# Row maxima of two softmax attentions: plain reductions over merged tiles, and another order of the steps

## The chip, the cores and the metric

One program runs on all 8 cores of a Trainium2 chip. The time is the device time of the slowest core, in microseconds (us). PE is TensorE, DVE VectorE, ACT ScalarE, POOL GpSimd and SP SyncE, from whose queue the DMAs named here are issued.

## The reference

The program is a small eight-part network: a state-space layer, several expert layers, retention layers, and three attentions. Two of the attentions matter here. Each works on one batch of 1024 tokens with 16 heads of 8 numbers, on each core. The first (stage a4) lets a query see all keys up to the end of its own page of 32 tokens, the second (stage a6) all keys up to itself:

```
allowed = pages[None, :] <= pages[:, None]                        # first
scores = where(allowed, einsum('bqhd,bkhd->bhqk', q, k) * scale, min)
causal = tril(ones((seq_len, seq_len)))                           # second
scores = where(causal, einsum('bhqd,bhkd->bhqk', Q, K) / sqrt(d_k), -inf)
attn = softmax(scores) ; out = attn @ v
```

## The kernel before

Both attentions run `attention_stage` (L1271), one after the other, with other layers between them. The 16 heads are four groups of four (`HG`), and the 1024 queries two halves of 512. A **step** is one group and one half of the queries. A half-0 step ("small") sees keys 0 to 511; a half-1 step ("large") sees all 1024. `STEPS` (L909) lists the eight steps: (0,0) (0,1) (1,0) (1,1) (2,0) (2,1) (3,1) (3,0). Each step has these parts:

- **Row scores** (`row`, PE L1373; units of `row_units`, L913). Queries stand on the 128 partitions, keys along the row, and one matmul writes one unit to a bank of the ring of three (banks 4 to 6). A small step has 16 units: four heads times widths 512, 384, 256 and 128. A large step has 32: the same 16 on the upper keys, and 16 units of 512 on the lower keys.
- **Row maxima** (DVE). A lower unit is reduced by a plain `tensor_reduce` (L1463) into `low_max`. A unit that ends at the diagonal goes through `tensor_tensor_reduce` (L1469), which adds `wide_mask` (zeros, then the 128 by 128 mask, made by POOL at L1340 and L1341) and takes the least of the negated scores; its starting value is `low_max` for upper units. It is recorded as a custom instruction and one that reads the accumulator.
- **Links** (`link`, L1474 to L1486): four short DVE operations split the 16 maxima of each query into three bfloat16 parts. **Turn** (`turn`): PE transposes them (L1379), DVE copies them (L1493), SP sends them by three DMAs (L1321) into three rows of the query operand `q_buf`.
- **Key scores** (`key`, PE L1394): keys on the partitions, queries along the row, all 128 contraction rows, so that the maxima are subtracted in the matmul. In the second attention each tile on the diagonal gets a further matmul (L1397) that adds the causal mask, 128 in all. In the first the page mask sits in rows 72 to 103 of both operands, which the row scores contract over too (`MAX_ROW` is 125).
- **Exponentials** (ACT L1437), two heads at a time, then **values** (PE L1410, four heads side by side, f32), a copy (ACT L1444), **finish** (PE transposes L1418, DVE L1499 and L1502).

`attention_order()` (L932) writes one order by hand from a list of costs: at each point PE takes a row unit, a turn, a key pair, a values group or a finish, whichever can start first; ties within 50 ns go by rank, which is `dve - ROWS_FIRST` for rows and `act` for keys. Links stand between the first row units of the next step, the turn after its fifth. All engines walk this order. PE is strictly in that order, so that a matmul that waits holds back all behind it.

The operands of groups 0, 1 and 2 have a buffer each (`BUFS` is 3). Group 3 takes the buffer of group 0: SP loads it after the maxima of step 3 (`n == 3`, twelve DMAs, L1050 and L1052), once the keys of steps 0 and 1 are done; the first row unit of a group waits for both halves (`ops.wait`). The second half of group 0 is loaded at the start of the stage.

Of the kernel before, what the change touches and what calls it, by code (L numbers as in the profile page):

```python
# [12 lines left out]
BF16 = mybir.dt.bfloat16  # L13
ALU = mybir.AluOpType
# [3 lines left out]
P = 128  # L18
# [904 lines left out]


ROW_UNITS = [row_units(half) for half in range(2)]
KEY_TILES = [key_tiles(half) for half in range(2)]
ROWS_BEFORE = [sum(len(ROW_UNITS[half]) for _, half in STEPS[:n]) for n in range(len(STEPS) + 1)]
TILES_BEFORE = [sum(len(KEY_TILES[half]) for _, half in STEPS[:n]) for n in range(len(STEPS) + 1)]
MASKED_BEFORE = [HALF_TILES * n for n in range(len(STEPS) + 1)]


def attention_order():  # L932
# [4 lines left out]
    for n, (_, half) in enumerate(STEPS):  # L937
        units = [("row", n, u) for u in range(len(ROW_UNITS[half]))]
# [12 lines left out]
    while row_items or key_items or values or ends:  # L951
# [27 lines left out]
        if what == "row":  # L979
            step, n, u = row_items.pop(0)  # L980
            out.append((step, n, u))
            if step == "turn":
                pe += 60
                dve = max(dve, pe + DELAY) + 280
                rows_set[n] = dve + 2500
            else:
                i, _, lo = ROW_UNITS[STEPS[n][1]][u]
                w = min(GRP, (i + 1) * P - lo)
                pe += w * 0.42 + 40
                dve = max(dve, pe + DELAY) + w * 1.05 + 120  # L990
# [279 lines left out]

def attention_stage(c, name, ops, v, o, v_buf, weights, sums_t, small_bf, junk, wide_mask, mask, key_mask):  # L1271

# [8 lines left out]
    recip = [c.small[:, 64 + N * i:64 + N * (i + 1)].rearrange("p (j h) -> p j h", h=HG) for i in range(2)]  # L1281
    low_max = c.small[:, 96:96 + N]
    max_parts = [small_bf[:, PARTS * N * i:PARTS * N * (i + 1)] for i in range(2)]
# [5 lines left out]
    for what, n, u in order:  # L1289
        if what in ("row", "turn", "finish"):  # L1290
# [3 lines left out]
    names = ("key_scores row_scores max_ready exp_ready values_added half_copied sums_turned normalised "  # L1294
             "maxima_split maxima_turned maxima_copied rows_set_even rows_set_odd values_ready recip_ready mask_ready rows_cleared dve")
    with c.stage(name, names) as (block, sems):
        s_ks, s_rs, s_max, s_exp, s_pv, s_half, s_turn, s_norm, s_split, s_mt, s_mc, *s_rows, s_v, s_rec, s_mask, s_zero, s_dve = sems

        def row_number(n, u):
            return ROWS_BEFORE[n] + u  # L1300

        def tile_number(n, t):
# [9 lines left out]
        def _(sp):  # L1312
# [4 lines left out]
            for n, (g, half) in enumerate(STEPS):  # L1317
# [32 lines left out]
        def _(pe):  # L1350
            def bank_free(*item):
                bank, before = slot_of[item]
                if before is not None:
                    what, n, u = before
                    if what == "row":
                        pe.wait_ge(s_max, row_number(n, u) + 1)
                    elif what == "turn":
                        pe.wait_ge(s_mc, n + 1)
                    else:
                        pe.wait_ge(s_norm, n + 1)  # L1360
                return bank

            def row(n, u):
                g, half = STEPS[n]
                i, h, lo = ROW_UNITS[half][u]
# [62 lines left out]
        def _(act):  # L1428
# [16 lines left out]

            steps = {"key": key, "copy": copy}
            for what, n, u in order:
# [4 lines left out]
        def _(dve):  # L1452
            def row(n, u):
                i, h, lo = ROW_UNITS[STEPS[n][1]][u]
                w = min((i + 1) * P, lo + GRP) - lo
                bank, _ = slot_of["row", n, u]
                at = h * HALF_TILES + i % HALF_TILES
                if u == 0 and n >= 2:
                    dve.wait_ge(s_split, n - 1)
                dve.wait_ge(s_rs, row_number(n, u) + 1)  # L1460
                scores, low, dst = c.bank(bank)[:, 0:w], low_max[:, at:at + 1], neg_max[n % 2][:, at:at + 1]
                if i >= HALF_TILES and lo == 0:
                    nc.vector.tensor_reduce(low, scores, AX.X, ALU.max, negate=True).then_inc(s_max, 1)  # L1463
                else:
                    if n == 0 and u == 0:
                        dve.wait_ge(s_mask, 2)
# [1075 lines left out]
def run_sublayers(c):  # L2542
# [9 lines left out]
    def softmax_attention(k, n, make_inputs, dst, w, by_page, gate=None, bias=None):  # L2552
# [6 lines left out]
        small_bf = cv.take(3 * P // 2).bitcast(BF16)  # L2559
        junk, wide_mask = cv.take(GRP).bitcast(BF16).rearrange("p (a b) -> p a b", a=2), cv.take(GRP)  # L2560
        free = c.regions[0][:, REGIONS[0] - HG * SEQ:]
# [9 lines left out]
        weights = [x.rearrange("p (h t) -> p h t", h=HG) for x in room]  # L2571
        attention_stage(c, f"{n}_attn", ops, v, c.nb, v_buf, weights, sums_t, small_bf, junk, wide_mask, c.const["page_mask" if by_page else "causal_mask"], None if by_page else c.causal_bf)
        output_stage(c, f"{n}_out", c.nb, c.ht, w["wo"], dst, gate=gate, bias=bias)
# [280 lines left out]
```

## Time and profile before

| | us |
|---|---|
| median of three runs | 1244.93 |
| lowest and highest | 1243.87, 1303.67 |
| the profiled execution | 1236.82 |
| its span, slowest core (7) | 1235.1 |
| spans of the eight cores | 1220.0 to 1235.1 |

The span goes from the first to the last instruction of a core. Stretches are given in us from its start. The first attention's stage runs from 642.0 to 783.4, the second's from 949.8 to 1095.9.

### The profile page before, as it was taken

Reading aid. Unit: us, or ns where it says so; the run is one execution under the profiler, and the core shown is the slowest. Engines: PE = TensorE matmul, PEld = TensorE weight load, DVE = VectorE, ACT = ScalarE, POOL = GpSimd, SP = SyncE. Lnnn points to the kernel's source line nnn. Section 1 sums busy time; section 2 is a strip of 40 time slices with the busy share of each in tenths; the row PEclk is TensorE's granted clock in tenths of the full one; section 3 lists DMA queues with packets and bytes.
Section 4 is the critical chain, followed back from the end, with each engine's and each line's share of the span. In section 5 each row is a group of like instructions: output and inputs, shape, how many; then the busy total and the mean of one; then the engine's idle time right before and its main releaser. Section 6 shows DMA issues by size and latency. Waiting matters only on the chain. (4 is left out here: it accounts for less than half of the span.)

```text
span 1235.1 us, 15385 instructions; the slowest of 8 cores (1220.0 to 1235.1 us)
## 1 busy us (share of the span) xinstructions
PE 999.4 (81%) x5026; PEld 488.6 (40%) x5026; DVE 775.4 (63%) x2048; ACT 488.0 (40%) x713; POOL 330.1 (27%) x216
## 2 busy tenths in 40 slices
PE   2988887676668779878858999799994899977868
PEld 1323323223426443444522333467662234343336
DVE  3779879896677462625658895432135888626725
ACT  2663232231310433443321667543433265741343
POOL 0279897884000631520171000100014000021000
PEclk9767779998658989988966999999997799997878
DMA  3357686762400000001163110000006111001000
GB/s 83 111 171 204 159 201 169 216 169 74 169 1 12 26 1 0 1 1 49 52 193 80 48 30 2 9 1 1 1 2 221 45 42 31 2 2 52 2 1 5
DMA packets 26543, 81.46 MB, mean 66 GB/s; under 512 B 5705, under 2 KB 11337, under 8 KB 25625
## 3 DMA queue, kind: packets, MB, share of 16 engines
q1 hardware_dynamic: 25937, 80.15, 23.1%
q8 instruction: 40, 0.66, 0.2%
q10 hardware_dynamic: 528, 0.34, 0.1%
q14 instruction: 38, 0.31, 0.1%
HBM read 74.58 MB, written 3.93 MB: 64 GB/s over the span
## 5 line engine op out<-in xcount | busy, mean ns | idle before, releaser
L680 DVE TENSOR_TENSOR_SCAN scratch<-psum,scratch 128x1024 f32<-128x1024 f32 x62 | 140.6, 2281 | 7.8 <-POOL scratch L604 7.2
L559 ACT ACTIVATE psum<-weights,small 128x1024 f32<-128x1024 f32 x62 | 69.4, 1121 | 144.9 <-DVE scratch L680 144.9
L1437 ACT ACTIVATE scratch<-psum 128x1024 f32<-128x1024 f32 (+1 forms) x96 | 88.2, 954 | 92.9 <-PE psum L1394 62.8
L2347 DVE SCALAR_TENSOR_TENSOR x_stream<-psum,expert_weights,x_stream 128x128 f32<-128x128 f32 x192 | 54.1, 344 | 99.5 <-PE psum L2259 88.1
L2259 PEld LDWEIGHTS psum<-weights,scratch 128*128 128x128 f32 x832 | 102.8, 197 | 20.3 <-issue 14.2
L433 PE MATMUL psum<-products,constants 128*128 128x512 f32 x176 | 102.0, 721 | 8.4 <-DVE products L688 8.4
L2259 PE MATMUL psum<-weights,scratch 128*128 128x128 f32 x832 | 106.8, 283 | 1.3 <-DVE expert_weights L2180 0.5
L1373 PE MATMUL psum<-weights 125*128 125x512 bf16 (+3 forms) x192 | 64.0, 387 | 34.4 <-DMA weights<-q_parts 29.6
L2304 ACT ACTIVATE scratch<-psum,weights 128x512 f32<-128x512 f32 x80 | 55.2, 690 | 89.4 <-PE psum L2244 89.4
L1463 DVE TENSOR_REDUCE small<-psum 128x1 f32<-128x512 f32 x128 | 84.7, 685 | 8.8 <-PE psum L1373 7.2
L2244 PE MATMUL psum<-scratch,weights 128*128 128x512 f32 (+1 forms) x192 | 77.6, 553 | 3.9 <-ACTq L2290 2.2
L1469 DVE CUSTOM_DVE_ANT_0 scratch<-psum,scratch 128x512 bf16<-128x512 f32 (+3 forms) x128 | 56.6, 487 | 29.9 <-PE psum L1373 29.7
L604 POOL TENSOR_TENSOR scratch<-weights,normed 128x1024 f32<-128x1024 f32 x22 | 53.4, 2442 | 60.9 <-DMA normed<-bc_rows 57.7
L1469 DVE CUSTOM_DVE_ANT_0 scratch<-psum,scratch,small 128x512 bf16<-128x512 f32 (+3 forms) x128 | 67.1, 544 | 4.1 <-PE psum L1373 3.3
L433 PEld LDWEIGHTS psum<-products,constants 128*128 128x128 f32 x176 | 39.6, 231 | 61.9 <-issue 35.0
L419 PE MATMUL psum<-scratch,part_rows_bf 96*128 96x512 bf16 x88 | 30.9, 437 | 39.7 <-DVE products L688 39.7
L688 DVE TENSOR_TENSOR products<-scratch,psum 128x1024 f32<-128x1024 f32 x44 | 53.7, 1220 | 14.2 <-PE psum L419 11.5
L1373 PE MATMUL psum<-scratch 125*128 125x512 bf16 (+3 forms) x192 | 55.7, 358 | 3.3 <-DVE small L1469 1.7
L82 PE MATMUL psum<-own_mask_bf,constants_bf 128*128 128x512 bf16 (+1 forms) x169 | 44.0, 374 | 14.1 <-PEq L67 9.8
L1394 PE MATMUL psum<-weights 128*128 128x512 bf16 (+3 forms) x192 | 51.4, 354 | 3.6 <-DMA weights<-scratch 2.2
L1373 PEld LDWEIGHTS psum<-weights 125*128 125x128 bf16 x192 | 17.6, 102 | 87.0 <-DVE small L1469 31.8
L604 POOL TENSOR_TENSOR scratch<-scratch,normed 128x1024 f32<-128x1024 f32 x21 | 49.2, 2350 | 5.6 <-DVE scratch L680 2.8
(386 smaller groups left out, 1829.0 us busy)
## 6 DMA issues: line engine op xcount, KB each, us to landing
normed<-bc_rows SPq DMA_DIRECT2D x43, 512.0 KB, 5.4
normed_again<-bc_rows SPq DMA_DIRECT2D x31, 512.0 KB, 6.1
normed_t<-bc_rows SPq DMA_DIRECT2D x10, 512.0 KB, 8.1
weights<-in_retention SPq DMA_DIRECT2D x1, 5066.5 KB, 17.4
weights<-in_wide_experts SPq DMA_DIRECT2D x1, 4193.0 KB, 16.9
weights<-in_gated_layer SPq DMA_DIRECT2D x1, 3868.5 KB, 14.3
weights<-k_parts SPq DMA_DIRECT2D x24, 96.0 KB
weights<-q_parts SPq DMA_DIRECT2D x24, 96.0 KB
```

The costliest lines, as they stand in the source:

```text
L433: ins = nc.tensor.matmul(c.bank(SUM_BANK + g), c.ident, read[:, dve_before(m) % 2, g * GRP:(g + 1) * GRP], start=False, stop=m % NSTATE == ...
L559: nc.scalar.activation(decay(m), delta[b][:, k, :], ACT.Exp, scale=neg_a[:, k, n:n + 1]).then_inc(s_dec, 1)
L604: nc.gpsimd.tensor_tensor(inp[:, m % DEPTH, :], du[b][:, k, :], b_slots[m % B_SLOTS], ALU.mult).then_inc(s_inp, 1)
L680: nc.vector.tensor_tensor_scan(state[:, m % DEPTH, :], decay(m), inp[:, m % DEPTH, :], 0.0, ALU.mult, ALU.add).then_inc(s_st, 1)
L1373: nc.tensor.matmul(c.bank(bank)[:, 0:hi - lo], q_buf[g % BUFS][0:MAX_ROW, at:at + P], k_buf[g % BUFS][0:MAX_ROW, keys:keys + hi - lo], sta ...
L1437: nc.scalar.activation(room_of(n, t)[:, 2 * pair:2 * pair + 2, 0:w], c.psum[:, first:first + 2, 0:w], ACT.Exp, scale=SCORE_SCALE).then_inc ...
L1463: nc.vector.tensor_reduce(low, scores, AX.X, ALU.max, negate=True).then_inc(s_max, 1)
L1469: nc.vector.tensor_tensor_reduce(junk[:, row_number(n, u) % 2, 0:w], scores, wide_mask[:, GRP - w:GRP], -1.0, low if lo else 3.0e38, ALU.a ...
L2244: nc.tensor.matmul(bank_of((e * nf + q) % 4), w1(e, f), src, start=True, stop=True).then_inc(s_h, 1)
L2259: ins = nc.tensor.matmul(bank[:, t * P:(t + 1) * P], hid[:, slot(g, e), f, t * P:(t + 1) * P], w2(e, f), start=(f == 0 and not own), stop= ...
L2304: nc.scalar.activation(hid[:, slot(g, e), f, :], bank_of((e * nf + q) % 4), func, bias=b1(e, f)).then_inc(s_ra, 1)
L2347: ins = nc.vector.scalar_tensor_tensor(out=d, in0=bank[:, t * P:(t + 1) * P], scalar=c.cw_flat[:, bass.ds(g * TG * NE + t * NE + e, 1)], i ...
```

## The change

Row units become **jobs**. A lower job is as before. At the diagonal, widths 256 and 128 are written for two and four heads side by side into one bank, so that a small step has 11 jobs (4 of 512, 4 of 384, 2 of two heads by 256, 1 of four by 128) and a large step 27. Every job ends in one plain `tensor_reduce`, with one result for each head. DVE adds no mask: the first attention has it in the operands, in the second a further matmul (`ident_bf` by `causal_bf`, 128 columns) is added to each diagonal row tile, 128 in the stage. `low_max` has two buffers, and a new first link (`join`, large steps only) takes the lower of both minima. `LINKS` is 5. `wide_mask` and its two POOL operations go. The planner's costs are changed and `ROWS_FIRST` falls from 2000 to 500. The steps become (0,0) (0,1) (1,0) (1,1) (2,1) (3,1) (3,0) (2,0). The code for jobs "copied" and "paired" belongs to `COPIED_TILES`, which is empty.

```diff
-STEPS = [(g, half) for g in range(NGROUPS - 1) for half in (0, 1)] + [(NGROUPS - 1, 1), (NGROUPS - 1, 0)]
+STEPS = [(0, 0), (0, 1), (1, 0), (1, 1), (2, 1), (3, 1), (3, 0), (2, 0)]
...
-def row_units(half):
-
-    if half == 0:
-        return [(i, h, 0) for i in reversed(range(HALF_TILES)) for h in range(HG)]
-    return [(i, h + x, lo) for i in reversed(range(HALF_TILES, NTB)) for h in range(0, HG, 2) for lo in (0, GRP) for x in (0, 1)]
+COPIED_TILES = ()
+
+
+def row_jobs(half):
...
+    jobs = []
+    for i in reversed(range(half * HALF_TILES, (half + 1) * HALF_TILES)):
...
+        lo = half * GRP
+        w = (i + 1) * P - lo
+        together = 1 if w > GRP // 2 else GRP // w
+        top = [("top", i, tuple(range(h, h + together)), lo, w) for h in range(0, HG, together)]
+        below = [("below", i, (h,), 0, GRP) for h in range(HG)] if half else []
+        while top or below:
+            jobs += below[0:together] + top[0:1]
+            below, top = below[together:], top[1:]
+    return jobs
...
-                i, _, lo = ROW_UNITS[STEPS[n][1]][u]
-                w = min(GRP, (i + 1) * P - lo)
-                pe += w * 0.42 + 40
-                dve = max(dve, pe + DELAY) + w * 1.05 + 120
+                what, _, heads, _, w = ROW_JOBS[STEPS[n][1]][u]
+                pe += len(heads) * (w * 0.42 + 20)
...
+                dve = max(dve, pe + DELAY) + len(heads) * w * 1.05 + 70
...
-            pe += 2 * (w * 0.42 + 40)
+            pe += 2 * (w * 0.42 + 10)
...
-ROWS_FIRST = 2000
+ROWS_FIRST = 500
...
-LINKS = 4
+LINKS = 5
...
-                if n % 2 == 1 and n >= 3 and g - 1 + BUFS < NGROUPS:
-                    sp.wait_ge(s_ks, 2 * TILES_BEFORE[n - 1])
+                if n == 3:
+                    sp.wait_ge(s_ks, 2 * TILES_BEFORE[2])
                     for side in (1, 0):
-                        ops.load(sp, g - 1 + BUFS, side)
+                        ops.load(sp, BUFS, side)
...
-            nc.gpsimd.memset(wide_mask[:, 0:GRP - P], 0.0).then_inc(s_mask, 1)
-            nc.gpsimd.tensor_copy(wide_mask[:, GRP - P:GRP], mask).then_inc(s_mask, 1)
-            pool.wait_ge(s_mask, 2)
...
-                at, hi = half * HG * GRP + h * GRP + i % HALF_TILES * P, min((i + 1) * P, lo + GRP)
-                keys = lo // GRP * HG * GRP + h * GRP
-                nc.tensor.matmul(c.bank(bank)[:, 0:hi - lo], q_buf[g % BUFS][0:MAX_ROW, at:at + P],
-                                 k_buf[g % BUFS][0:MAX_ROW, keys:keys + hi - lo], start=True, stop=True).then_inc(s_rs, 1)
-
+                for x, h in enumerate(heads):
...
+                        ins = nc.tensor.matmul(c.bank(bank)[:, x * w + begin - lo:x * w + end - lo], q_buf[g % BUFS][0:MAX_ROW, at:at + P],
+                                               k_buf[g % BUFS][0:MAX_ROW, keys:keys + end - begin], start=True, stop=True)
...
+                    if key_mask is not None and lo + w == (i + 1) * P:
+                        ins = nc.tensor.matmul(c.bank(bank)[:, (x + 1) * w - P:(x + 1) * w], c.ident_bf, key_mask, start=False, stop=True,
+                                               skip_group_check=True)
+                ins.then_inc(s_rs, 1)
...
-                if i >= HALF_TILES and lo == 0:
-                    nc.vector.tensor_reduce(low, scores, AX.X, ALU.max, negate=True).then_inc(s_max, 1)
...
-                    if row_number(n, u) >= 2:
-                        dve.wait_ge(s_max, row_number(n, u) - 1)
-                    nc.vector.tensor_tensor_reduce(junk[:, row_number(n, u) % 2, 0:w], scores, wide_mask[:, GRP - w:GRP], -1.0,
-                                                   low if lo else 3.0e38, ALU.add, ALU.min, dst).then_inc(s_max, 1)
...
+                    scores = c.bank(bank)[:, 0:len(heads) * w].rearrange("p (h k) -> p h k", k=w)
+                    nc.vector.tensor_reduce(dst, scores, AX.X, ALU.max, negate=True).then_inc(s_max, 1)
+
+            def join(n):
+
+                if STEPS[n][1] == 0:
+                    return
+                dve.wait_ge(s_max, MAXIMA_BEFORE[ROWS_BEFORE[n + 1]])
+                low, high = (by_head(x)[:, :, 0:BELOW_TILES] for x in (low_max[n % 2], neg_max[n % 2]))
+                nc.vector.tensor_tensor(high, low, high, ALU.min).then_inc(s_join, 1)
...
                 if k == 0:
-                    dve.wait_ge(s_max, ROWS_BEFORE[n + 1])
+                    join(n)
+                    return
+                k -= 1
+                if k == 0:
+                    if STEPS[n][1]:
+                        dve.wait_ge(s_join, HALVES_BEFORE[n + 1])
```

## Rows read from the trace of the kernel before

**Rows 1.** The page's head.
```profile
span 1235.1 us, 15385 instructions; the slowest of 8 cores (1220.0 to 1235.1 us)
```

**Rows 2.** Stretches of the first attention; its columns in each row, then clock, DMA, GB/s.
```profile
642.00:650.00 8.00, 6.52 (x16) 1.63 (x16) 7.29 (x33) 0.90 (x1) 6.80 (x4) 0.50 0.40 113
650.00:678.20 28.20, 23.57 (x99) 7.19 (x99) 25.89 (x86) 5.92 (x9) 1.57 (x4) 0.68 0.34 76
678.20:760.20 82.00, 80.05 (x528) 27.95 (x528) 73.21 (x249) 53.50 (x70) 0.40 (x1) 0.98 0.12 31
760.20:783.40 23.20, 20.87 (x168) 6.26 (x167) 2.63 (x11) 17.82 (x25) 0.00 (x0) 1.00 0.01 2
```

**Rows 3.** The same stretches of the second attention.
```profile
949.80:957.50 7.70, 6.53 (x16) 1.64 (x16) 7.01 (x33) 1.12 (x1) 6.68 (x4) 0.50 0.37 113
957.50:986.00 28.50, 23.19 (x115) 8.22 (x115) 26.14 (x86) 6.01 (x9) 1.91 (x4) 0.74 0.14 40
986.00:1071.70 85.70, 84.87 (x609) 33.87 (x609) 73.44 (x250) 53.84 (x70) 0.40 (x1) 0.97 0.11 30
1071.70:1095.90 24.20, 22.48 (x200) 8.46 (x199) 2.33 (x11) 17.81 (x25) 0.00 (x0) 1.00 0.01 2
```

**Rows 4.** Groups of VectorE by shape, first attention: count, busy us, mean ns.
```profile
L1463 DVE TENSOR_REDUCE small<-psum 128x1 f32<-128x512 f32 x64 | 42.4, 685 | 3.3 <-PE psum L1373 2.4
L1469 DVE CUSTOM_DVE_ANT_0 scratch<-psum,scratch,small 128x512 bf16<-128x512 f32 x16 | 11.7, 744 | 0.0
L1469 DVE CUSTOM_DVE_ANT_0 scratch<-psum,scratch 128x512 bf16<-128x512 f32 x16 | 10.8, 686 | 9.5 <-PE psum L1373 9.3
L1469 DVE CUSTOM_DVE_ANT_0 scratch<-psum,scratch,small 128x128 bf16<-128x128 f32 x16 | 5.2, 346 | 0.6 <-PE psum L1373 0.3
L1469 DVE CUSTOM_DVE_ANT_0 scratch<-psum,scratch 128x128 bf16<-128x128 f32 x16 | 4.2, 289 | 2.9 <-PE psum L1373 2.9
```

**Rows 5.** TensorE in order of time, second attention: start us, us, line.
```profile
1080.01 0.38 PE L1394 MATMUL psum<-weights 128*128 128x512 bf16 x1
1080.22 0.22 PE L1397 MATMUL psum<-constants_bf 128*128 128x128 bf16 x1
1080.37 1.06 PE L1410 MATMUL psum<-normed_t,scratch 128*32 128x512 f32 x8
1081.37 0.34 PE L1394 MATMUL psum<-weights 128*128 128x384 bf16 x1
1081.54 0.22 PE L1397 MATMUL psum<-constants_bf 128*128 128x128 bf16 x1
1081.60 0.33 PE L1394 MATMUL psum<-weights 128*128 128x384 bf16 x1
```

**Rows 6.** From the last maxima of a large step to its first key scores.
```profile
671.48 0.18 DVE L1478 CAST scratch<-small 128x16 bf16<-128x16 f32 x1
...
675.25 1.80 SPq L1321 DMA_DIRECT2D weights<-scratch  x3
678.25 1.03 PE L1394 MATMUL psum<-weights 128*128 128x512 bf16 x2 [0.54 <-DMA weights<-scratch]
```

**Rows 7.** VectorE's first link of three later steps, in order of time.
```profile
699.92 0.17 DVE L1478 CAST scratch<-small 128x16 bf16<-128x16 f32 x1
...
710.24 0.17 DVE L1478 CAST scratch<-small 128x16 bf16<-128x16 f32 x1
...
730.12 0.17 DVE L1478 CAST scratch<-small 128x16 bf16<-128x16 f32 x1
```

**Rows 8.** What the row scores' weight load waited for, 678 to 760 us.
```profile
  DVE small L1469: 18.9, 42
```

**Rows 9.** SyncE's loads of the fourth head group, and DMA after them.
```profile
703.65 2.59 SPq L1321 DMA_DIRECT2D scratch<-scratch  x3
713.57 0.66 SPq L1052 DMA_DIRECT2D weights<-q_parts  x1
...
716.00:718.00 2.00, 1.78 (x13) 0.47 (x12) 1.97 (x7) 1.50 (x2) 0.00 (x0) 1.00 0.07 17
```

More of the change, by code:

```diff
@@ L908 @@
 RING_BANKS = (4, 5, 6)
-STEPS = [(g, half) for g in range(NGROUPS - 1) for half in (0, 1)] + [(NGROUPS - 1, 1), (NGROUPS - 1, 0)]
+STEPS = [(0, 0), (0, 1), (1, 0), (1, 1), (2, 1), (3, 1), (3, 0), (2, 0)]
 TURN_AFTER = 5
-def row_units(half):
-    if half == 0:
-        return [(i, h, 0) for i in reversed(range(HALF_TILES)) for h in range(HG)]
-    return [(i, h + x, lo) for i in reversed(range(HALF_TILES, NTB)) for h in range(0, HG, 2) for lo in (0, GRP) for x in (0, 1)]
+COPIED_TILES = ()
+def row_jobs(half):
+    jobs = []
+    for i in reversed(range(half * HALF_TILES, (half + 1) * HALF_TILES)):
+        if i in COPIED_TILES:
+            w = (i + 1) * P // 2
+            jobs += [(what, i, (h,), lo, w) for h in range(HG) for what, lo in (("copied", 0), ("paired", w))]
+            continue
+        lo = half * GRP
[7 more added lines that the diff above has]
+    return jobs
 def key_tiles(half):
     return [(j, GRP - max(0, j * P - half * GRP)) for j in range((half + 1) * HALF_TILES)]
-ROW_UNITS = [row_units(half) for half in range(2)]
+ROW_JOBS = [row_jobs(half) for half in range(2)]
+BELOW_TILES = HALF_TILES - len(COPIED_TILES)
 KEY_TILES = [key_tiles(half) for half in range(2)]
-ROWS_BEFORE = [sum(len(ROW_UNITS[half]) for _, half in STEPS[:n]) for n in range(len(STEPS) + 1)]
+ROWS_BEFORE = [sum(len(ROW_JOBS[half]) for _, half in STEPS[:n]) for n in range(len(STEPS) + 1)]
+ALL_JOBS = [job for _, half in STEPS for job in ROW_JOBS[half]]
+COPIES_BEFORE = [sum(job[0] == "copied" for job in ALL_JOBS[:r]) for r in range(len(ALL_JOBS) + 1)]
+MAXIMA_BEFORE = [sum(job[0] != "copied" for job in ALL_JOBS[:r]) for r in range(len(ALL_JOBS) + 1)]
+HALVES_BEFORE = [sum(half for _, half in STEPS[:n]) for n in range(len(STEPS) + 1)]
 TILES_BEFORE = [sum(len(KEY_TILES[half]) for _, half in STEPS[:n]) for n in range(len(STEPS) + 1)]
-MASKED_BEFORE = [HALF_TILES * n for n in range(len(STEPS) + 1)]
 def attention_order():
@@ L937, in attention_order @@
     for n, (_, half) in enumerate(STEPS):
-        units = [("row", n, u) for u in range(len(ROW_UNITS[half]))]
+        units = [("row", n, u) for u in range(len(ROW_JOBS[half]))]
         for k in range(LINKS):
@@ L986, in attention_order @@
             else:
-                i, _, lo = ROW_UNITS[STEPS[n][1]][u]
-                w = min(GRP, (i + 1) * P - lo)
-                pe += w * 0.42 + 40
-                dve = max(dve, pe + DELAY) + w * 1.05 + 120
+                what, _, heads, _, w = ROW_JOBS[STEPS[n][1]][u]
+                pe += len(heads) * (w * 0.42 + 20)
+                if what == "copied":
+                    act = max(act, pe + DELAY) + w * 0.83 + 180
+                    ring.append(act)
+                    continue
+                if what == "paired":
+                    dve = max(dve, act) + 80
+                dve = max(dve, pe + DELAY) + len(heads) * w * 1.05 + 70
             ring.append(dve)
@@ L1268, in wait, with attention_stage @@
         eng.wait_ge(self.c.loaded[n], self.base[n] + self.once * (half == 0) + self.LOADS * (g // BUFS + 1))
-def attention_stage(c, name, ops, v, o, v_buf, weights, sums_t, small_bf, junk, wide_mask, mask, key_mask):
+def attention_stage(c, name, ops, v, o, v_buf, weights, sums_t, small_bf, scores_copy, key_mask):
     nc = c.nc
@@ L1281, in attention_stage @@
     recip = [c.small[:, 64 + N * i:64 + N * (i + 1)].rearrange("p (j h) -> p j h", h=HG) for i in range(2)]
-    low_max = c.small[:, 96:96 + N]
+    low_max = [c.small[:, 96 + N * i:96 + N * (i + 1)] for i in range(2)]
+    by_head = lambda x: x.rearrange("p (h i) -> p h i", i=HALF_TILES)
     max_parts = [small_bf[:, PARTS * N * i:PARTS * N * (i + 1)] for i in range(2)]
@@ L1354, in bank_free @@
                     what, n, u = before
-                    if what == "row":
-                        pe.wait_ge(s_max, row_number(n, u) + 1)
+                    if what == "row" and ROW_JOBS[STEPS[n][1]][u][0] == "copied":
+                        pe.wait_ge(s_cps, copy_number(n, u) + 1)
+                    elif what == "row":
+                        pe.wait_ge(s_max, max_number(n, u) + 1)
                     elif what == "turn":
@@ L1364, in row @@
                 g, half = STEPS[n]
-                i, h, lo = ROW_UNITS[half][u]
+                what, i, heads, lo, w = ROW_JOBS[half][u]
                 if u == 0:
@@ L1370, in row @@
                 bank = bank_free("row", n, u)
-                at, hi = half * HG * GRP + h * GRP + i % HALF_TILES * P, min((i + 1) * P, lo + GRP)
-                keys = lo // GRP * HG * GRP + h * GRP
-                nc.tensor.matmul(c.bank(bank)[:, 0:hi - lo], q_buf[g % BUFS][0:MAX_ROW, at:at + P],
-                                 k_buf[g % BUFS][0:MAX_ROW, keys:keys + hi - lo], start=True, stop=True).then_inc(s_rs, 1)
+                for x, h in enumerate(heads):
+                    at = half * HG * GRP + h * GRP + i % HALF_TILES * P
+                    begin = lo
+                    while begin < lo + w:
+                        end = min(lo + w, (begin // GRP + 1) * GRP)
+                        keys = begin // GRP * HG * GRP + h * GRP + begin % GRP
+                        ins = nc.tensor.matmul(c.bank(bank)[:, x * w + begin - lo:x * w + end - lo], q_buf[g % BUFS][0:MAX_ROW, at:at + P],
+                                               k_buf[g % BUFS][0:MAX_ROW, keys:keys + end - begin], start=True, stop=True)
+                        begin = end
+                    if key_mask is not None and lo + w == (i + 1) * P:
+                        ins = nc.tensor.matmul(c.bank(bank)[:, (x + 1) * w - P:(x + 1) * w], c.ident_bf, key_mask, start=False, stop=True,
+                                               skip_group_check=True)
+                ins.then_inc(s_rs, 1)
             def turn(n, _):
@@ L1444, in copy, with row @@
                 nc.scalar.activation(grp(sums_t, n % 2), c.bank(OUT_BANK), ACT.Copy).then_inc(s_half, 1)
-            steps = {"key": key, "copy": copy}
+            def row(n, u):
+                what, _, _, _, w = ROW_JOBS[STEPS[n][1]][u]
+                if what != "copied":
+                    return
+                x = copy_number(n, u)
+                act.wait_ge(s_rs, row_number(n, u) + 1)
+                if x >= 2:
+                    act.wait_ge(s_max, MAXIMA_BEFORE[paired_rows[x - 2]] + 1)
+                bank, _ = slot_of["row", n, u]
+                nc.scalar.activation(scores_copy[:, x % 2, 0:w], c.bank(bank)[:, 0:w], ACT.Copy).then_inc(s_cps, 1)
+            steps = {"key": key, "copy": copy, "row": row}
             for what, n, u in order:
@@ L1453, in row @@
             def row(n, u):
-                i, h, lo = ROW_UNITS[STEPS[n][1]][u]
-                w = min((i + 1) * P, lo + GRP) - lo
+                what, i, heads, _, w = ROW_JOBS[STEPS[n][1]][u]
+                if what == "copied":
+                    return
                 bank, _ = slot_of["row", n, u]
-                at = h * HALF_TILES + i % HALF_TILES
-                if u == 0 and n >= 2:
+                if max_number(n, u) == MAXIMA_BEFORE[ROWS_BEFORE[n]] and n >= 2:
                     dve.wait_ge(s_split, n - 1)
@@ L1460, in row @@
                 dve.wait_ge(s_rs, row_number(n, u) + 1)
-                scores, low, dst = c.bank(bank)[:, 0:w], low_max[:, at:at + 1], neg_max[n % 2][:, at:at + 1]
-                if i >= HALF_TILES and lo == 0:
-                    nc.vector.tensor_reduce(low, scores, AX.X, ALU.max, negate=True).then_inc(s_max, 1)
-                else:
-                    if n == 0 and u == 0:
-                        dve.wait_ge(s_mask, 2)
-                    if row_number(n, u) >= 2:
-                        dve.wait_ge(s_max, row_number(n, u) - 1)
-                    nc.vector.tensor_tensor_reduce(junk[:, row_number(n, u) % 2, 0:w], scores, wide_mask[:, GRP - w:GRP], -1.0,
-                                                   low if lo else 3.0e38, ALU.add, ALU.min, dst).then_inc(s_max, 1)
+                to = low_max[n % 2] if what == "below" else neg_max[n % 2]
@@ new lines, in row @@
+                dst = by_head(to)[:, heads[0]:heads[-1] + 1, i % HALF_TILES]
+                if what == "paired":
+                    x = copy_number(n, u) - 1
+                    dve.wait_ge(s_cps, x + 1)
+                    copied = scores_copy[:, x % 2, 0:w]
+                    nc.vector.tensor_tensor_reduce(copied, c.bank(bank)[:, 0:w], copied, -1.0, 3.0e38, ALU.max, ALU.min, dst).then_inc(s_max, 1)
+                else:
+                    scores = c.bank(bank)[:, 0:len(heads) * w].rearrange("p (h k) -> p h k", k=w)
+                    nc.vector.tensor_reduce(dst, scores, AX.X, ALU.max, negate=True).then_inc(s_max, 1)
@@ L2559, in softmax_attention @@
         small_bf = cv.take(3 * P // 2).bitcast(BF16)
-        junk, wide_mask = cv.take(GRP).bitcast(BF16).rearrange("p (a b) -> p a b", a=2), cv.take(GRP)
+        scores_copy = cv.take(2, GRP)
         free = c.regions[0][:, REGIONS[0] - HG * SEQ:]
@@ L2571, in softmax_attention @@
         weights = [x.rearrange("p (h t) -> p h t", h=HG) for x in room]
-        attention_stage(c, f"{n}_attn", ops, v, c.nb, v_buf, weights, sums_t, small_bf, junk, wide_mask, c.const["page_mask" if by_page else "causal_mask"], None if by_page else c.causal_bf)
+        attention_stage(c, f"{n}_attn", ops, v, c.nb, v_buf, weights, sums_t, small_bf, scores_copy, None if by_page else c.causal_bf)
         output_stage(c, f"{n}_out", c.nb, c.ht, w["wo"], dst, gate=gate, bias=bias)
```

12 lines of the change are left out of this document (10 added, 2 removed).

## The prediction

> **What bounds the kernel now.** I read the cores' spans first [rows 1]: the change touches two stages of 141.4 and 146.1 us in 1235.1, and nothing outside. Then I cut each stage into four stretches [rows 2, 3]. In the opening (642 to 650, 650 to 678.2) DVE is busy 7.3 of 8 and 25.9 of 28.2 us, PE's clock is mostly at the lower level, and ACT hardly works: DVE's maxima set the pace. In the middle (678.2 to 760.2) DVE is busy 73.2 of 82, and PE 80.05. In the tail (760.2 to 783.4) DVE has 2.6 us of work, and PE and ACT empty what is left. The second attention has the same four stretches.
>
> A busy PE is not a full PE, so I count its work by distances between starts [rows 5]: a 512-column score matmul is followed after 0.21 us, a 384 one after 0.17, a mask matmul after 0.06 (between 0.05 and 0.06), a values group of four heads by 512 after 1.00; by columns, 256 takes 0.11, 128 0.055, and values of 384, 256 and 128 0.79, 0.57, 0.36. Row scores are 96 of 512 and 32 of each other width, 31 us; key scores the same; values 24 x 1.00 + 8 x (0.79 + 0.57 + 0.36) = 38; turns and finishes about 5. Sum 105 us at the upper clock. About 15 of these lie before 678.2, so 90 are left for the 105.2 us to 783.4, with 1 to 2 more for a clock still low at first (0.98 in the middle stretch). PE stands still for some 13 us of the 105, and in the second attention, with 6 us of key masks more in 109.9 us, for some 11. In the middle its loads of row weights wait 42 times for a masked maximum to free a bank [rows 8]; those 18.9 us are mostly hidden behind the matmul before. PE and DVE are both nearly full, and neither alone is the bound.
>
> **The change part by part.**
> *DVE's maxima.* Each operation's successor starts about 0.08 us before its recorded end. By that the plain reduce of 512 costs 685 - 80 = 0.605 us, the masked one 0.61, and 0.66 with a start value; at 128 columns 0.21 and 0.27 [rows 4]. Between them I go by columns, 0.13 us for each 128. A small step costs 4 x (0.61 + 0.47 + 0.34 + 0.21) = 6.5 us, a large one 16 x 0.605 + 4 x (0.66 + 0.53 + 0.40 + 0.27) = 17.1. After: diagonal jobs 4 x 0.605 + 4 x 0.47 + 3 x 0.605 = 6.1; a large step 9.7 + 6.1 + 0.1 for the join = 15.9. That is 0.4 + 1.2 = 1.6 us for each group, 6.4 for each attention. A merged reduce stands in no row: at best it is a 512 one (0.605), at worst the sum of its parts (0.68 for two, 0.84 for four), which would take back 8 x 0.39 = 3.1. I take the first, since it reads as many columns.
> *The opening.* Step 0 ends 0.4 us earlier, but the next row unit waits for the second half's load, so nothing is gained. Step 1 is paced by DVE: its maxima end 1.2 us earlier. What follows stays: first link at 671.48, turn and SP's DMA at 675.25, first key scores at 678.25 [rows 6], 6.8 us, with one more link and the same five jobs before the turn (plus 0 to 0.2). Gain 1.2 us in each attention (0.8 to 2).
> *Middle and tail.* DVE loses 6.4 - 1.2 - 0.4 = 4.8 us more. If PE were the pace none of it would show, if DVE were, all, and up to 2 us more, since three merged jobs cover a values group of 1.00 us where three 128-wide ones (0.6 us) don't. How much of PE's work shows can be read off: the second attention has 128 x 0.055 = 7.0 us of PE work more on the same DVE work (109.0 against 108.9 us), and is 146.1 - 141.4 = 4.7 us longer, two thirds [rows 2, 3, 5]. The rest, with the better cover, I give to DVE: 2.8 us (0 to 6.8).
> *Masks on PE.* None in the first attention. In the second 128 more matmuls of 0.055 us, 7.0 us. By the two thirds above 4.7 show (0, if all fall where PE waits, to 7.0).
> The Trainium skill, "TensorE: Matmul & The Clock Gate", section "Back-to-back issue gap", says that in a stream of weight loads and matmuls a 128-column one takes some 81 ns, not 56. By it the masks would be an estimated 10.4 us; the starts in [rows 5] have 0.05 to 0.06 with a weight load to each, so the trace disagrees, and I keep 7.0.
> *POOL's two operations and the mask wait* cost nothing now (POOL is idle but for 9 us of the stage [rows 2]) and save nothing.
> *Order of steps.* Group 3's rows move from the seventh step to the sixth, its load does not. Its twelve DMAs are issued behind the maxima of step 3 (703.65), the last at 713.57, and traffic has died by 718 (0.07 of it left after 716) [rows 9]: landed near 716.5. Today the group's rows start at 730. After, only one large step stands ahead. Today the small step 4 takes 710.24 - 699.92 = 10.3 us and the large step 5 730.12 - 710.24 = 19.9 [rows 7], after the change about 18. Its rows would end near 718, and PE wants the next ones 1.5 us ahead, near 716.5. So the wait is about met: I take 0, at most 1 to 2 us in each attention, with everything behind it in PE's order held, keys and values too. SP's queue gains: the maxima of step 4, today right behind these loads, come later than them.
> *Two small steps last, ROWS_FIRST, costs.* Today 23.2 us follow the last maxima, with two steps' key work in them, so the final turn and its DMA (some 4 us) are covered. With rows less far ahead less is left over; with a small step (5 to 6 us of ACT) and part of a large one there is still cover. I take 0 (2 us less, to 4 more if the cover is gone).
>
> Sum: first attention -1.2 - 2.8 = -4.0; second -4.0 + 4.7 = +0.7. Together -3.3. The profiled execution took 1236.82, span 1235.1, so it would take 1233.5. That execution is 8.1 below the median; the same -3.3 on 1244.93 gives 1241.6, and I say 1241.5.
>
> **The rivals.**
> *A, PE is the pace, slower.* Place: the middle of both stages. DVE's savings don't show behind the opening, the masks do in full: 2 x -1.2 + 7.0 = +4.6, 1249.5. For it: PE is busy 80 of 82 and 84.9 of 85.7 us [rows 2, 3]. Against: the bank waits of [rows 8]. It decides once the masks that show exceed what DVE gives in both stages, from under 3.5 us each.
> *B, DVE is the pace.* All 4.8, and part of the cover, show in both stages, and masks fall into PE's waits: 2 x (-1.2 - 5.3) + 1 = -12, 1233. For it: DVE 73 of 82 us, and a small step that takes 10.3 us for 6.5 of maxima [rows 7]. Against: the two thirds.
> *C, the load of group 3 comes late.* 2 to 3 us in each stage with a cold spell behind it: -3.3 + 5 = +1.7, 1246.5.
> *D, it doesn't do what it says:* merged reduces cost as their parts, 2 x 3.1 back at most, -3.3 + 3 = 0, 1245.
>
> **How the numbers follow.** Forecast (-1 to -8) 0.50; A 0.20; B 0.19; C 0.07; D 0.04. The ends: -11 to -14 for B, +6.5 for A with a stalled load. I give 1231.5 to 1251, leaving out the outer part of B and of A with C. All cases lie within 2% (25 us, about what a measurement of this kernel can tell from no change); faster by more would need 9% off both stages. Chances: faster 0.02, same 0.95, slower 0.03.
>
> **What would show it.** DVE: no accumulator records, 152 reduces in each stage in place of 128 masked and 64 plain ones, its busy time in a stage down by about 6 (of 109) or more, as overlaps are counted. PE: 128 more mask matmuls in the second stage alone, 0.055 us apart from the next. First key scores of step 1 near 677 (now 678.25). First stage 137 to 138 us, second 146 to 147: this pair is the test. If both shrink by 5 or more, B; if the first stays above 139.5 and the second passes 151, A. If the sixth step's first row waits for q_parts by over 1 us, C. A reduce of four heads by 128 over 0.75 us would be D. The prediction is wrong in its reasoning if the second stage shrinks by over 2 us, or the first grows.

## The result, and the profile after

The changed kernel's median is 1241.91 us (four runs, 1226.28 to 1299.67) against 1253.04 for the kernel before, run beside it. In some executions, of any kernel here, one die's cores show a lower granted clock and the time is longer; the ratios leave these out, and where a profiled execution had it (the last two experiments) the other die is read. The ratio is 0.9862, interval 0.982 to 0.9905, and in a second timing ("again", below) 0.9917, interval 0.9881 to 0.9953: some 10 to 17 us less. The forecast was 3.3 less, 1241.5 on the median known then. The sign came out as stated, while the size of the gain was too small by a factor of 3 to 5. That the median of 1241.91 is so near to 1241.5 is luck: it lies halfway between an execution of 1228.29 and one of 1255.54, and neither is near it. The profiled execution took 1228.29 us against 1236.82.

Both sides of the comparison were cut at the two stages, from the start of the first row-score matmul to the end of the last normalisation, on each of the eight cores. The table has the medians over the cores of one profiled execution, in us; "lost to the clock" is the time for which the granted clock stood at the lower level, times one half.

| | first stage | second stage | step 1's first key scores | lost to the clock |
|---|---|---|---|---|
| before | 141.5 | 146.7 | 36.3, 36.7 | 14.4, 14.3 |
| changed | 136.9 | 144.1 | 34.7, 34.4 | 13.0, 7.5 |
| forecast | 137.5 | 147.4 | 35.1, 35.5 | |

The first stage is where the forecast put it. The second, to be 0.7 longer, is 2.6 shorter; by the prediction's own sign (it shrinks by over 2 us) the reasoning on it is wrong. The two stages give 7.2 us; the medians of the unchanged stretches ahead of, between and behind them moved by +2.6, -1.1 and +1.6.

The same stretches of the changed kernel, on core 3, first attention, as in [rows 2] (step 0, to the first key scores of step 1, to the last maxima, to the end). Each row has the start and end of the stretch and its length, then the busy time of PE, weight loads, DVE, ACT and POOL with their instructions, the granted clock, and the DMA's share and GB/s:

```profile
638.60:646.60 8.00, 5.46 (x16) 1.41 (x16) 6.14 (x11) 1.02 (x1) 6.46 (x2) 0.50 0.39 114
646.60:672.00 25.40, 21.43 (x104) 6.86 (x105) 23.82 (x51) 5.80 (x9) 1.65 (x4) 0.77 0.34 85
672.00:747.80 75.80, 75.00 (x494) 26.91 (x494) 66.50 (x138) 51.96 (x65) 0.40 (x1) 0.97 0.13 33
747.80:775.00 27.20, 24.18 (x196) 7.54 (x195) 3.22 (x14) 19.83 (x31) 0.00 (x0) 1.00 0.01 2
```

and second attention, as in [rows 3]:

```profile
941.30:949.00 7.70, 5.76 (x32) 2.43 (x32) 6.14 (x11) 1.24 (x1) 6.37 (x2) 0.72 0.44 118
949.00:976.30 27.30, 24.24 (x151) 11.03 (x152) 23.83 (x51) 6.09 (x9) 1.72 (x4) 0.75 0.16 42
976.30:1056.50 80.20, 80.11 (x638) 35.70 (x637) 67.20 (x139) 52.47 (x65) 0.40 (x1) 1.00 0.12 31
1056.50:1086.00 29.50, 27.09 (x245) 10.77 (x243) 3.17 (x13) 20.21 (x31) 0.00 (x0) 1.00 0.01 2
```

DVE is busy 99.7 us in the first stage where it was 109.0. In the second attention's first stretch PE's clock is 0.72, where it was 0.50: it rose while PE had only row scores to do, as before, but now with a mask matmul behind each.

DVE's maxima by shape in the first stage, as in [rows 4]:

```profile
L1523 DVE TENSOR_REDUCE small<-psum 128x1 f32<-128x512 f32 x96 | 63.3, 684 | 16.7 <-PE psum L1411 16.4
L1523 DVE TENSOR_REDUCE small<-psum 128x1 f32<-128x384 f32 x32 | 16.9, 550 | 0.6 <-PE psum L1411 0.5
L1523 DVE TENSOR_REDUCE small<-psum 128x2 f32<-128x512 f32 x16 | 10.7, 684 | 0.6 <-PE psum L1411 0.6
L1523 DVE TENSOR_REDUCE small<-psum 128x4 f32<-128x512 f32 x8 | 5.5, 683 | 0.0
```

Four heads by 128 take 683 ns and two by 256 take 684, as 512 of one head do. In the middle the loads of row weights wait for the maxima 24 times, 9.6 us:

```profile
  DVE small L1523: 9.6, 24
```

In [rows 8] they waited 42 times and 18.9 us behind the masked maxima alone. The load of group 3 and its first row job, with the maxima of step 3 sent first:

```profile
696.68 1.74 SPq L1356 DMA_DIRECT2D scratch<-scratch  x3
706.67 0.67 SPq L1078 DMA_DIRECT2D weights<-q_parts  x1
...
711.53 0.60 PE L1436 MATMUL psum<-scratch 128*128 128x512 bf16 x2
711.97 0.68 PE L1411 MATMUL psum<-weights 125*128 125x512 bf16 x2
```

The last of twelve loads is issued at 706.67, PE starts on group 3's rows (weights) at 711.97, right behind a pair of key scores, with no wait on a DMA. The row masks in the second attention (L1415), in order of time:

```profile
1001.12 0.39 PE L1411 MATMUL psum<-scratch 125*128 125x512 bf16 x1
1001.35 0.22 PE L1415 MATMUL psum<-constants_bf 128*128 128x128 bf16 x1
1001.41 0.60 PE L1411 MATMUL psum<-scratch 125*128 125x512 bf16 x2
```

From 1001.35 to 1001.41 is 0.06 us for a mask, as in [rows 5].

### The profile page after: what moved, and what is told of

Its sections match the earlier page's. It is cut to its first block and busy times, and to the rows that moved or that the text cites. A ratio compares the mean times of both kernels' runs of the same rounds, so it can differ in the third digit from the quotient of the medians.

```text
span 1226.6 us, 15065 instructions; the slowest of 8 cores (1213.0 to 1226.6 us)
## 1 busy us (share of the span) xinstructions
PE 981.8 (80%) x5154; PEld 490.3 (40%) x5154; DVE 759.3 (62%) x1720; ACT 489.6 (40%) x713; POOL 327.7 (27%) x212
## 5 line engine op out<-in xcount | busy, mean ns | idle before, releaser
L1523 DVE TENSOR_REDUCE small<-psum 128x1 f32<-128x512 f32 (+3 forms) x304 | 184.7, 656 | 40.8 <-PE psum L1411 24.7
L433 PE MATMUL psum<-products,constants 128*128 128x512 f32 x176 | 98.8, 698 | 14.1 <-DVE products L688 14.1
L1411 PE MATMUL psum<-weights 125*128 125x512 bf16 (+3 forms) x192 | 59.6, 381 | 33.0 <-DMA weights<-q_parts 18.4
L2311 PEld LDWEIGHTS psum<-scratch,weights 128*128 128x128 f32 x192 | 37.5, 204 | 32.0 <-issue 26.8
L1436 PE MATMUL psum<-scratch 128*128 128x512 bf16 (+3 forms) x192 | 48.5, 327 | 1.9 <-ACT scratch L1479 1.3
L103 POOL MEMSET weights<- 64x4096 f32 x2 | 7.0, 3506 | 160.5 <-POOLq L67 160.5
```

Source lines behind the costliest of these rows:

```text
L433: ins = nc.tensor.matmul(c.bank(SUM_BANK + g), c.ident, read[:, dve_before(m) % 2, g * GRP:(g + 1) * GRP], start=False, stop=m % NSTATE == ...
L1411: ins = nc.tensor.matmul(c.bank(bank)[:, x * w + begin - lo:x * w + end - lo], q_buf[g % BUFS][0:MAX_ROW, at:at + P], k_buf[g % BUFS][0:MA ...
L1436: ins = nc.tensor.matmul(c.bank(KEY_BANK + 2 * (unit % 2) + m)[:, 0:w], k_buf[g % BUFS][:, keys:keys + P], q_buf[g % BUFS][:, at:at + w], ...
L1523: nc.vector.tensor_reduce(dst, scores, AX.X, ALU.max, negate=True).then_inc(s_max, 1)
L2311: nc.tensor.matmul(bank_of((e * nf + q) % 4), w1(e, f), src, start=True, stop=True).then_inc(s_h, 1)
```

## The experiments

Each stage length below is the median over cores as above, first and second attention; ratios are times against the kernel before, with their intervals. "The opening" is the part up to step 1's first key scores.

**again**: the changed kernel, timed once more.

> The changed kernel itself, to size the whole. In the two profiled executions the stages shrank by 4.6 us (first, median of the cores 141.5 to 136.9) and 2.6 us (second, 146.7 to 144.1), 7 in all, while the timed runs say 17. If the stages are all there is, this run is 6 to 9 us faster than before; if the change acts outside them too, 15 to 19.

Stages 136.8 and 143.9; ratio 0.9917 (0.9881 to 0.9953), 10 us, between 6 and 15. That is near the 7 that the stages show, and just beyond the 9 stated. The 17 of the first timing rests on two executions of each kernel and isn't found in any stretch.

**old_steps**: the changed kernel with the old order of steps.

> The changed kernel with the old order of steps. If the order is worth nothing (my prediction took 0), the stages stay at 136.9 and 144.1 within 0.7 us. Rival: the order carries the gain of the middle, and without it the stages are 2 to 4 us longer each, the first back at 139 to 141.

```diff
-STEPS = [(0, 0), (0, 1), (1, 0), (1, 1), (2, 1), (3, 1), (3, 0), (2, 0)]
+STEPS = [(g, half) for g in range(NGROUPS - 1) for half in (0, 1)] + [(NGROUPS - 1, 1), (NGROUPS - 1, 0)]
```

136.9 and 143.9, ratio 0.9915 (0.9891 to 0.9939): nothing is seen of the order, and the rival that it carries the gain falls.

**before_new_steps**: the kernel before with the new order, and SP's loads of group 3 at the same place.

> The kernel before with only the new order of steps. If the order is worth nothing: 141.5 and 146.7 within 0.7 us. Rival, the order carries the gain: 138 and 143. If group 3's load is late for it, the stages grow by 1 to 2 us.

142.3 and 147.3, ratio 0.9997 (0.9973 to 1.0022). Nothing is gained; the stages are 0.8 and 0.6 longer, about at the edge of what two executions differ by.

**before_pe_masks**: the price of the row masks on PE, alone.

> The kernel before, with the 128 row masks of the second attention added on PE as well (DVE adds them as before, so they are added twice). The first stage is unchanged, 141.5. My prediction's price: the second is 4.7 us longer (146.7 to 151.4), 7.0 at most. The theory formed from the traces: the masks keep PE's clock up in the opening (low for 18.9 and then 10.2 us before, for 4.8, 7 to 10, and 0 or 3.4 us after), which gives part back, so that the second stage is only 1 to 3 us longer and its second cold spell is gone or shorter on most cores.

```diff
...
+                if key_mask is not None and hi == (i + 1) * P:
+                    nc.tensor.matmul(c.bank(bank)[:, hi - lo - P:hi - lo], c.ident_bf, key_mask, start=False, stop=True,
+                                     skip_group_check=True).then_inc(s_rs, 1)
```

142.5 and 148.9, ratio 1.0024 (0.9997 to 1.0051). The masks, 7.0 us of PE work, make the second stage 2.2 us longer, not 4.7. The first stage, whose code is unchanged, is 1.0 longer here, so the 2.2 are good to about 1 us. Lost to the clock in it are 7.7 us instead of 14.3. Core 7 in the second stage, up to step 1's key scores and from there to the end, first this kernel:

```profile
934.50:970.80 36.30, 29.88 (x177) 11.82 (x178) 32.69 (x118) 7.18 (x10) 8.64 (x7) 0.83 0.19 55
970.80:1083.30 112.50, 109.72 (x888) 46.97 (x888) 76.37 (x258) 71.50 (x95) 0.40 (x1) 0.99 0.08 23
```

and the kernel before, in the execution "before_again":

```profile
935.90:972.20 36.30, 29.88 (x131) 9.92 (x131) 32.95 (x118) 7.17 (x10) 8.67 (x7) 0.69 0.20 56
972.20:1082.40 110.20, 106.12 (x805) 42.03 (x805) 76.12 (x260) 71.48 (x95) 0.40 (x1) 0.99 0.08 23
```

The opening takes 36.3 us in both, with the clock at 0.83 against 0.69 and DVE busy for 32.7 and 33.0 of it: neither masks nor clock are seen in its length, as if DVE set its pace. Behind it 112.5 against 110.2 (medians 112.4 and 110.2).

**rows_2000**: the changed kernel with the planner's rank for rows back.

> The changed kernel with ROWS_FIRST back at 2000. My prediction put it with the edits worth nothing: stages 136.9 and 144.1 within 0.7 us. Rival, it carries part of the gain: stages 1.5 us longer or more.

```diff
-ROWS_FIRST = 500
+ROWS_FIRST = 2000
```

137.9 and 146.2, that is 1.0 and 2.1 longer. Alone these would carry little: kernels whose code for the second stage is the changed kernel's had it at 143.9 to 145.9. But that spread lies in the opening (34.3 to 35.6 us). Behind it the same four had 109.6 or 109.7, and the first stage, where its code is the changed kernel's, 101.9 to 102.0; with the old value the medians are 111.6 and 103.6. Core 5, second stage behind the opening, this kernel and then "again":

```profile
974.10:1085.70 111.60, 107.12 (x881) 46.80 (x881) 70.27 (x151) 71.17 (x95) 0.40 (x1) 1.00 0.09 23
964.90:1074.50 109.60, 107.12 (x881) 46.41 (x881) 70.14 (x151) 72.59 (x95) 0.40 (x1) 1.00 0.09 23
```

The instructions of PE, DVE and ACT are as many in both, the clock is full, and it takes 2.0 us longer. So the smaller value is worth some 1.6 and 2.0 us there, of which a shorter opening in this execution (34.0 against 34.7 to 35.1) hides a part in the first stage. The ratio, 0.999 (0.9912 to 1.0068), was too wide to say more, as it was for the next three.

**unmerged**: narrow tiles reduced one head at a time.

> The changed kernel with narrow tiles unmerged: 64 plain reduces of 256 and 128 columns in each stage in place of 24 merged ones. DVE's work rises by 3.1 us in each stage by my sums (8 passes of 0.39). If DVE's savings show by about 60%, as the first stage says (4.6 of 6.4 us of DVE work), each stage is 2 to 3 us longer, 139 to 140 and 146 to 147. If banks that are held longer are worth more than DVE's time, 4 us or more. If merging is worth nothing, under 0.7.

```diff
-        together = 1 if w > GRP // 2 else GRP // w
+        together = 1
```

138.6 and 145.9, 1.7 and 1.8 longer. DVE's groups by shape in the first stage:

```profile
L1523 DVE TENSOR_REDUCE small<-psum 128x1 f32<-128x256 f32 x32 | 12.5, 416 | 1.8 <-PE psum L1411 1.6
L1523 DVE TENSOR_REDUCE small<-psum 128x1 f32<-128x128 f32 x32 | 8.5, 283 | 2.2 <-PE psum L1411 2.1
```

Less the overlap of 0.08 us, 32 x (0.336 + 0.203) = 17.2 us in place of 24 x 0.604 = 14.5: 2.7 us of DVE work, of which two thirds show. That is slightly under the 2 to 3 expected, and far from 4, so nothing is seen of a gain from fuller banks apart from DVE's time.

**page_masks**: the row masks in the first attention too.

> The changed kernel with 128 row masks also in the first attention (the page mask, which its operands hold already, added once more, so that nothing of the result changes). PE's work there rises by 7.0 us. By my prediction's two thirds: first stage 136.9 + 4.7 = 141.6. By the clock theory: its low spells shrink as in the second stage (lost in the clock 13.5 us to 6 to 9), 1.5 to 2 us come back, first stage 139 to 140. The second is unchanged.

```diff
-                    if key_mask is not None and lo + w == (i + 1) * P:
...
+                    row_mask = c.page_bf if key_mask is None else key_mask
+                    if lo + w == (i + 1) * P:
...
```

138.3 and 144.4. 7.0 us of PE work lengthen the first stage by 1.4 to 1.5; lost to the clock are 6.7 us instead of 13.0 to 13.5. My two thirds had said 4.7. The first stage on core 1, split as in the next experiment:

```profile
639.70:673.50 33.80, 27.22 (x167) 11.03 (x167) 30.30 (x63) 6.87 (x10) 8.10 (x5) 0.85 0.34 90
673.50:777.60 104.10, 101.12 (x769) 39.14 (x769) 69.55 (x150) 72.25 (x95) 0.40 (x1) 1.00 0.09 25
```

Behind the opening the stage takes 104.1 us instead of 101.9 to 102.0 (medians over cores), 2.1 to 2.2 longer, as in before_pe_masks; the opening is 34.2 instead of 34.7 to 35.1.

**page_masks_opening**: the same masks in steps 0 and 1 alone.

> The same, with the added masks in the first two steps alone (32 matmuls). If what the clock gives back is real and lies in the opening: low spells as short as with all 128, and the first stage 0.5 to 2 us shorter than 136.9. If the masks' small price in the second stage has another cause (hidden in waits): 136.9 to 138.

```diff
...
+                    if lo + w == (i + 1) * P and (key_mask is not None or n < 2):
...
```

136.3 and 145.9, lost to the clock in the first stage 8.9. The clock comes up early with the 32 matmuls, and the stage is 0.5 to 0.7 us shorter: at the lower end of the range, and within what executions differ by. The first stage on core 1, to step 1's key scores and from there, this kernel:

```profile
632.70:667.00 34.30, 26.97 (x152) 10.41 (x153) 30.94 (x64) 6.82 (x10) 8.11 (x5) 0.80 0.34 89
667.00:768.90 101.90, 98.65 (x689) 34.34 (x689) 68.80 (x149) 71.81 (x95) 0.40 (x1) 0.98 0.09 25
```

and "again" on the same core:

```profile
628.30:663.10 34.80, 28.52 (x120) 8.86 (x120) 29.82 (x62) 6.81 (x10) 8.10 (x5) 0.65 0.34 85
663.10:765.10 102.00, 98.47 (x689) 34.16 (x689) 69.78 (x151) 71.61 (x95) 0.40 (x1) 0.99 0.09 25
```

The clock in the opening is 0.80 against 0.65, the opening 0.5 us shorter, the rest the same.

**before_again**: the kernel before once more.

> The kernel before, unchanged, for the spread between two executions of one program. The first stage has stood at 136.9 and 136.8 in two executions of one kernel, and the second, in kernels whose code of it was the same, at 144.1, 143.9, 144.4 and 145.9. Expected 141.5 and 146.7, each within 1 us. If either is off by over 1.5, differences of 2 us between single executions carry no verdict.

141.6 and 146.9, ratio 1.0008 (0.9984 to 1.0032). The stages repeat within 0.3 us here, within 1.0 in the first stage of before_pe_masks, whose code there is unchanged. Behind the opening they repeat within 0.1 us here, within 0.5 there.

**before_rows_500**: the planner's rank alone.

> The kernel before with ROWS_FIRST 500 alone. With it back at 2000 the changed kernel's stages were 1.0 and 2.1 us longer. If the rank itself is worth that, here the stages are 140.5 and 145 to 146. If it pays only with the lighter maxima, 141.5 to 142.5 and 146.7 to 147.5.

```diff
-ROWS_FIRST = 2000
+ROWS_FIRST = 500
```

146.4 and 151.0, ratio 1.0067 (1.0039 to 1.0094): 4.8 and 4.1 us longer, beyond both cases. The first stage on core 4 up to step 1's key scores, to the last row scores, to the end:

```profile
630.40:666.20 35.80, 29.99 (x116) 9.06 (x117) 32.94 (x118) 7.12 (x10) 8.64 (x7) 0.64 0.38 86
666.20:749.70 83.50, 81.80 (x544) 29.65 (x544) 72.81 (x244) 53.12 (x70) 0.40 (x1) 0.98 0.11 30
749.70:775.90 26.20, 20.10 (x150) 5.96 (x150) 2.66 (x15) 18.29 (x26) 0.00 (x0) 1.00 0.01 1
```

and the kernel before (before_again), same core:

```profile
631.90:668.20 36.30, 30.08 (x115) 8.98 (x115) 32.84 (x118) 7.19 (x10) 8.77 (x7) 0.64 0.35 85
668.20:749.60 81.40, 79.59 (x523) 27.91 (x523) 72.89 (x247) 52.82 (x70) 0.40 (x1) 0.98 0.11 31
749.60:773.40 23.80, 21.48 (x174) 6.44 (x170) 2.93 (x13) 18.41 (x26) 0.00 (x0) 1.00 0.01 2
```

The middle is 2.1 us longer at the same work of DVE (72.8 and 72.9), the tail 2.4 longer, with PE busy 20.1 of 26.2 where it was 21.5 of 23.8. Rows put behind keys end later, and the keys left to the tail run there with PE waiting for the exponentials. Why the same value helps the changed kernel is only argued: its DVE is busy for 9 us less.

**short_links**: a shorter chain to step 1's key scores.

> The changed kernel with the links of steps 0 and 1 in a row and their turn after one row job in place of five. In the opening PE waits for step 1's maxima to arrive; DVE's four row jobs between last maximum and turn take 4 x 0.6 us. If the opening is bound by this chain: first key scores of step 1 2 us earlier (34.7 to 32.7, 34.4 to 32.5) and both stages 1.5 to 2 us shorter, 135 and 142.3. If PE's work behind is bound otherwise (the rows put off come back later), under 0.7 us.

```diff
-                units.insert(2 * k, ("link", n - 1, k))
+                units.insert(k if n in (1, 2) else 2 * k, ("link", n - 1, k))
...
-            units.insert(LINKS + TURN_AFTER, ("turn", n - 1, 0))
+            units.insert(LINKS + (1 if n in (1, 2) else TURN_AFTER), ("turn", n - 1, 0))
```

**short_links_masks**: with the opening's masks too.

> The same, with the opening's masks in the first attention too (32 matmuls of steps 0 and 1, which left the first stage at 136.3 and the clock low for 4 to 5 us less). If both add: first stage 134 to 134.7, second 142.3. If the clock gives nothing, as short_links.

These two are read on cores 4 to 7. On them the changed kernel ("again") has 137.0 and 144.3; short_links 135.6 and 143.2, short_links_masks 134.5 and 143.4. Core 7, first stage, short_links:

```profile
629.60:661.30 31.70, 25.36 (x110) 7.78 (x110) 29.76 (x58) 6.73 (x10) 8.15 (x5) 0.72 0.38 95
661.30:764.60 103.30, 99.66 (x698) 35.89 (x698) 71.75 (x155) 71.33 (x95) 0.40 (x1) 0.98 0.10 25
```

and "again":

```profile
630.50:663.40 32.90, 26.84 (x119) 8.12 (x119) 29.70 (x62) 6.70 (x10) 8.10 (x5) 0.71 0.38 93
663.40:765.50 102.10, 98.50 (x689) 34.29 (x689) 69.84 (x151) 71.69 (x95) 0.40 (x1) 0.99 0.10 25
```

On this core the key scores come 1.2 us earlier, the rest is 103.3 instead of 102.1, and all is given back. In the medians of cores 4 to 7 they come 2.9 us earlier, the rest is 103.1 instead of 101.9, and the stage is 1.4 shorter: about half is given back. That the rows put off come later is the likely reason, and isn't shown. With the masks the first stage is another 1.1 us shorter (2.0 over all eight cores). Ratios 0.995 (0.9923 to 0.9978) and 0.9928 (0.9904 to 0.9952); against 0.9862 and 0.9917 of the changed kernel on other chips, and with two executions each behind them, whole times don't show either as the faster, though the stages do.

## Why the prediction was right in its sign and wrong in its size

- *What bounds the stages: PE and DVE, both nearly full.* Held. Taking 2.7 us of DVE work back cost 1.7 (unmerged), adding 7.0 of PE work 1.4 to 2.2: both show in part, neither in full. The masked maxima themselves were never put back alone, so the worth of plain reduces without merging is what is left over, not a measurement.
- *DVE's sums.* Held: 1.6 us for each group with the merged reduce at the price of a 512 one, measured 683 ns. Rival D is out.
- *The opening, -1.2.* Too small: 1.6 in the first stage, 2.3 in the second (1.3 and 2.4 in "again"). Why the second gained more stays open: its clock came up early, and page_masks has a shorter opening with it too, but in before_pe_masks the opening stayed as it was.
- *Middle and tail, -2.8.* Held in the first stage: the rest behind step 1's first key scores fell from 105.2 to 102.0.
- *Masks on PE, +4.7.* This step failed, and with it the second stage's +0.7. The price was read from key masks (second against first stage) and given to row masks. Measured for row masks: 2.2 in before_pe_masks, 1.4 in page_masks. Behind the opening the second stage went from 110.2 to 109.6; with the 2.8 forecast for middle and tail, the masks took back 2.2, not 4.7. With the row masks in both attentions, the second still takes 144.4 - 138.3 = 6.1 us longer, with 7.0 us of key masks. So the same matmul has another price at another place. The reason is argued: key masks stand between a key matmul and the exponential that waits for it, row masks in jobs that PE issues ahead of a busy DVE. No run takes the key masks out, so another difference between the two attentions could hold a part of the 6.1.
- *The clock.* The prediction left it as it was. The masks halve the time lost to it (14.3 to 7.5; 13.5 to 6.7 in page_masks), since the clock rises some 3 to 6 us into the stage instead of 17 to 22; it falls again for a time from some 7 to 13 us on, and the low spell near step 1's first key scores is shorter or gone. Little of it comes back as time (0.5 to 0.7 us in page_masks_opening, 1.1 with short links), as is to be expected where DVE sets the opening's pace.
- *Order of steps, 0.* Held, by two experiments. *Group 3's load* (C): no wait. *ROWS_FIRST and costs, 0:* failed for the rank: 1.0 and 2.1 us in the changed kernel (1.6 and 2.0 behind the opening), and 4 to 5 the other way in the kernel before. The planner's new costs were not run by themselves.
- *Rivals.* A is out (second stage shorter, first far from 139.5). B's time, 1233, is near the measured 10 to 17 us less, but its mark, both stages shorter by 5, isn't there.

What stays open: of the 10 to 17 us of the timed runs the stages show 7.2 (7.6 in "again"). The interval of "again" (6 to 15 us) holds that, the first one (12 to 22) doesn't. The rest lies in stretches whose code is the same, and no experiment placed it.

## What to carry to other kernels

Read the price of added work from rows at the place where it will stand: the same matmul seems to cost 0.87 of its time ahead of a waiting exponential, and cost 0.2 to 0.3 of it among the row scores. With two engines nearly full, a cut in one showed here by about two thirds. Test a planner's constants anew after each change of the costs: one value was worth -1 to -2 us for each stage in one kernel and +4 to +5 in the other. When a change of 0.5% is looked for, cut the stages out on every core; here they mostly repeated within 1 us while whole times moved by more than 10. Cut them once more where the spread ends: behind the opening one code repeated within 0.5 us.

## What the runs showed that I had not expected

Outside the two stages, in an expert stage whose code no kernel here changes, the granted clock of the two dies differs in one execution of the kernel before ("before_again"). Two stretches on core 1, and then the same on core 5:

```profile
820.50:826.50 6.00, 6.00 (x31) 4.39 (x30) 1.58 (x5) 1.32 (x2) 0.00 (x0) 0.81 0.01 3
826.60:835.50 8.90, 8.90 (x52) 6.43 (x51) 1.58 (x5) 4.14 (x6) 0.00 (x0) 1.00 0.00 0
...
820.50:826.50 6.00, 6.00 (x35) 4.33 (x35) 1.58 (x5) 1.92 (x4) 0.00 (x0) 1.00 0.01 3
826.60:835.50 8.90, 8.90 (x57) 6.80 (x56) 1.58 (x5) 3.65 (x6) 0.00 (x0) 1.00 0.00 0
```

Core 1 is at 0.81 for some 6 us, then at full clock, and so on through the stage, as are cores 0, 2 and 3, while core 5, like 4, 6 and 7, stays at full clock on the same work; the stretch between the attentions took 173 us on cores 0 to 3 and 166 on 4 to 7. That is as much as the whole change is worth. The Trainium skill, "TensorE: Matmul & The Clock Gate", section "Seeing it yourself", tells of a limit of 13/16 of the clock for a whole die once three of its cores run dense matmuls, which holds while the load lasts. The 0.81 on all cores of one die agrees with it. That it comes on one die of two under the same load, and goes again after some 6 us while PE stays busy, does not, and here the rows decide.
